# Base, router and expert weights multiplied as plain fp32, with left and right output columns in two halves of TensorE's columns

## The edit

No weight of the third step is split any more. The layer-normed tokens stay fp32 (`x32`, 64 columns for each contraction step). For each step two products are issued: left 256 output columns into partitions 0 to 63 of the sum, right 256 into partitions 64 to 127. The router does the same with even and odd contraction steps, and a fold adds the two. The two halves of a finished chunk are complete results, copied out by VectorE and ScalarE, each stored by its own queue. The products of `keep_warm` among the base pieces are gone; those around the transposes stay.

```diff
-            def from_raw(i, steps):
...
+            def column_halves(c, rows_of, source, opens=False, closes=False):
+
+                for right in range(2):
+                    part = slice(right * HALF_COLS, (right + 1) * HALF_COLS)
+                    ins = pe.matmul(ps[right * NQ:(right + 1) * NQ, BANK["b", c], part], rows_of, source[:, part],
+                                    start=opens, stop=closes)
                 return ins
...
+            def base_piece(i):
+
+                _, c, j = ORDER[i]
                 slot, count = weight_ring(i)
-                pe.wait_ge(x32_ready, 1)
+                own_arrived(j)
                 pe.wait_ge(raw_in[slot], count)
...
+                for k in range(KP):
+                    ins = column_halves(c, x32[:, j * KP + k, :], raw[:, slot, columns(k)],
+                                        closes=i == len(ORDER) - 1 and k == KP - 1)
+                ins.then_inc(w_used, 1)
+
+            def router(kt):
+
+                if kt % AW_KP == 0:
+                    pe.wait_ge(extra_in[kt // AW_KP], 16)
+                if kt % KP == 0:
+                    own_arrived(kt // KP)
+                odd = kt % 2
+                source = extra_raw[kt // AW_KP].rearrange("p (k c) -> p k c", k=AW_KP)[:, kt % AW_KP, :]
+                return pe.matmul(ps[odd * NQ:(odd + 1) * NQ, LORA, 0:AW], x32[:, kt, :], source,
+                                 start=kt < 2, stop=kt >= KT - 2)
...
-                    if i == UNSPLIT:
-                        from_raw(i, range(KP // 2, KP)).then_inc(w_used, 1)
+                    base_piece(i)
+                    if i == FOLD_H_AT:
                         fold_h()
-                    if i + 1 < LAST:
-                        own_pass(i + 1, own_x3, 0)
-                    if i == LAST:
-                        own_pass(i, own_x3, 0, closes=True).then_inc(low_summed, 1)
-                        narrow_low(i).then_inc(w_used, 1)
-                    elif i != UNSPLIT:
-                        own_pass(i, own_x3, 1).then_inc(w_used, 1)
...
-                    if UNSPLIT + 1 < i < ADD_LORA_AT:
-
-                        keep_warm(2, OWN_TURN[0], own_att(0), att[:, 0:4, :, :].rearrange("p k h t -> p (k h t)"))
...
+            def store_out_right(c):
+
+                summed, rows, target = out_part(c, 1)
+                act.wait_ge(*out_closed(c))
+                act.activation(rows, summed, ACT.Copy).then_inc(out_right, 1)
+                act.wait_ge(out_right, c + 1)
+                act.dma_start(target, rows).then_inc(stored, 16)
...
+            def store_out_left(c):
+
+                summed, rows, _ = out_part(c, 0)
+                dve.wait_ge(*out_closed(c))
+                dve.tensor_copy(rows, summed).then_inc(out_left, 1)
```

More of the change, by code:

```diff
@@ L63 @@
 AT = {piece: i for i, piece in enumerate(ORDER)}
-HALVED = AT["o", CH - 1, 2], AT["o", CH - 1, 3], AT["b", OUT_CH - 1, 2], AT["b", OUT_CH - 1, 3]
+HALVED = AT["o", CH - 1, 2], AT["o", CH - 1, 3]
 HURRY = {i: n for n, i in enumerate(HALVED)}
@@ L69 @@
 MOMENTS_LATE = (2, 2, 4)
-TURN_HW_AT, SPLIT_HW_AT, ADD_LORA_AT = (AT["b", 0, 0] + late for late in (3, 4, 4))
-UNSPLIT = AT["b", 0, 0]
-LAST = AT["b", OUT_CH - 1, PIECES - 1]
+FOLD_H_AT, TURN_HW_AT, ADD_LORA_AT = (AT["b", 0, 0] + late for late in (0, 2, 3))
+FIRST_B = AT["b", 0, 0]
+HALF_COLS = COLS // 2
 CHUNKS = [(s, g) for g in range(GROUPS) for s in "kqv"] + [("o", c) for c in range(CH)] + [("b", c) for c in range(OUT_CH)]
@@ L105, in perceiver_layer @@
         xT = sb("xT", [P, KT, T, 2], f32r)
-        own3 = xT[:, :, :, :].rearrange("p k t h -> p (k t h)")[:, 0:KT * P].rearrange(
-            "p (k h t) -> p k h t", k=KT, h=2)
         att = sb("att", [P, KT, 2, NQ], f32r)
@@ L116, in perceiver_layer @@
         flat = work[:, :, :].rearrange("p a n -> p (a n)")
-        expert_bs = sb("expert_bs", [P, 2, DOUT], f32r)
-        aw = sb("aw", [P, KT, 2, AW], f32r)
         OB_ROW, BASE_BIAS_ROW = NQ, NQ + 32
@@ L157, in perceiver_layer @@
         h = work[0:NQ, 7, TILES * NQ:TILES * NQ + EXPERTS * RANK]
-        hwT = sb("hwT", [P, 2, NQ], f32r)
+        hwT = sb("hwT", [P, NQ])
         routing = work[0:NQ, 7, TILES * NQ + EXPERTS * RANK:COLS]
@@ L163, in perceiver_layer @@
         route_max, top2_sum, top2_inv = (routing[:, 7 * EXPERTS + n:7 * EXPERTS + n + 1] for n in range(3))
-        h_parts = work[:, 6, 0:2 * AW]
-        x32 = work[:, 5, 0:KP * NQ].rearrange("p (k t) -> p k t", k=KP)
+        h_parts = work[:, 6, 0:AW]
+        x32 = sb("x32", [P, KT, NQ])
         ps = ctx.enter_context(nc.psum_tensor("ps", [P, 8, COLS], fp32))
@@ L194, in perceiver_layer @@
         xn_turned, xT_hi_ready, xT_ready = sem("xn_turned"), sem("xT_hi_ready"), sem("xT_ready")
-        x32_ready, low_summed = sem("x32_ready"), sem("low_summed")
-        extra_hi_ready, extra_ready, lora_done = sem("extra_hi_ready"), sem("extra_ready"), sem("lora_done")
+        x32_even, x32_odd, lora_done = sem("x32_even"), sem("x32_odd"), sem("lora_done")
         w_hi_ready, w_ready, w_used = sem("w_hi_ready"), sem("w_ready"), sem("w_used")
@@ L207, in perceiver_layer @@
         x2_added, own_affine = sem("x2_added"), sem("own_affine")
-        low_ready = sem("low_ready")
         h_parts_stored, h_folded, h_ready = sem("h_parts_stored"), sem("h_folded"), sem("h_ready")
@@ L212, in perceiver_layer @@
         hw_turned, hwT_ready = sem("hw_turned"), sem("hwT_ready")
-        out_summed, out_ready = sem("out_summed"), sem("out_ready")
+        out_summed, out_left, out_right = sem("out_summed"), sem("out_left"), sem("out_right")
         stored = sem("stored")
@@ L219, in columns, with out_part, out_closed @@
             return slice(n * COLS, (n + 1) * COLS)
-        def out_parts(c):
-            return (slice(0, COLS),) if c < OUT_CH - 1 else (slice(0, COLS // 2), slice(COLS // 2, COLS))
+        def out_part(c, right):
+            rows = slice(NQ, P) if right else slice(0, NQ)
+            start = c * COLS + right * HALF_COLS
+            return ps[rows, BANK["b", c], right * HALF_COLS:(right + 1) * HALF_COLS], \
+                x[rows, start:start + HALF_COLS], out[:, start:start + HALF_COLS]
+        def out_closed(c):
+            return (out_summed, c + 1) if c < OUT_CH - 1 else (w_used, len(ORDER))
         def ring(r):
@@ L234, in weight_ring @@
             return ring(CTX_PIECES + i)
[L236 to L245, removed]
         @block.sync
@@ L259, in _ @@
                 before = r - RING
-                if before == CTX_PIECES + UNSPLIT:
-                    sp.wait_ge(w_used, UNSPLIT + 1)
+                if before >= CTX_PIECES + FIRST_B:
+                    sp.wait_ge(w_used, before - CTX_PIECES + 1)
                 elif before >= CTX_PIECES:
-                    sp.wait_ge(w_ready, splits(before - CTX_PIECES))
+                    sp.wait_ge(w_ready, before - CTX_PIECES + 1)
                 elif before >= 0:
@@ L282, in _ @@
             for c in range(OUT_CH):
[L283 to L286, removed]
+                _, source_rows, target = out_part(c, 0)
+                sp.wait_ge(out_left, c + 1)
+                sp.dma_start(target, source_rows).then_inc(stored, 16)
+            sp.wait_ge(stored, 16 * 2 * OUT_CH)
         @block.gpsimd
@@ L363, in split, with keep_own @@
                 act.activation(w[:, i % SLOTS, 0, part], raw[:, slot, part], ACT.Copy).then_inc(w_hi_ready, 1)
[L365 to L374, removed]
+            def keep_own(n):
+                act.wait_ge(xn_turned, 4 + n + 1)
+                act.activation(x32[:, 4 * n:4 * n + 4, :],
+                               ps[:, OWN_TURN[n], 0:4 * NQ].rearrange("p (k t) -> p k t", k=4), ACT.Copy)\
+                   .then_inc(x32_even, 1)
             def store_o(c):
@@ L423, in store_h_parts @@
                 act.wait_ge(lora_done, 1)
-                act.activation(h_parts, ps[:, LORA, 0:2 * AW], ACT.Copy).then_inc(h_parts_stored, 1)
+                act.activation(h_parts, ps[:, LORA, 0:AW], ACT.Copy).then_inc(h_parts_stored, 1)
             def store_h():
                 act.activation(h, ps[0:NQ, H_BANK, 0:EXPERTS * RANK], ACT.Copy).then_inc(h_ready, 1)
[L430 to L435, removed]
             def store_k(g):
@@ L532, in _ @@
                 after.setdefault(last_piece("o", c) + late, []).append((store_o, c))
-            first_b = AT["b", 0, 0]
-            for i in range(3, len(ORDER)):
+            for i in range(3, FIRST_B):
                 if i in HURRY:
                     split_first_half(i)
-                if i != UNSPLIT:
-                    split(i)
+                split(i)
                 for step, g in after.get(i, ()):
                     step(g)
[L541 to L561, removed]
+            for step, g in after.get(FIRST_B, ()):
+                step(g)
+            store_o(CH - 1)
+            load_table(ACT.Sqrt)
+            ln_root(3)
+            for c in range(2, CH):
+                normalise_own(c)
```

(131 more changed lines are left out.)

## The computation

```python
x = x + fake_quant(layernorm(x)) @ fake_quant(ctx)
x = x + attention(layernorm(x))              # 32 heads of 64, qkv (2048 x 6144), output (2048 x 2048)
y = layernorm(x)
logits = y @ W_router.T                      # 8 experts
combine = top-2 of softmax(logits), rescaled to sum to 1, placed in (n, 8)
h = einsum('nd,erd->ner', y, A)              # rank 16, so 128 columns
expert = einsum('ner,eor->no', h * combine, B) * 2
x = x + y @ W_base.T + b_base + expert
```

## Where the time went without the edit

| | us |
|---|---|
| median of 3 runs | 297.86 |
| lowest, highest | 296.85, 298.34 |
| profiled execution, its time | 297.49 |
| profiled execution, span of its slowest core | 295.7 |
| spans of the eight cores | 292.8 to 295.7 |

### Its profile

The page is one execution under the profiler, slowest core; times in us unless marked ns, Lnnn a source line. Parts: engine busy times, 40 slices in busy tenths (PEclk is TensorE's granted clock), DMA queues, the critical chain, the costliest instruction groups (busy, mean ns, idle before and its releaser), DMA issues.

```text
span 295.7 us, 2972 instructions; the slowest of 8 cores (292.8 to 295.7 us)
## 1 busy us (share of the span) xinstructions
PE 252.7 (85%) x1087; PEld 178.3 (60%) x1087; DVE 219.2 (74%) x207; ACT 202.1 (68%) x208; POOL 12.0 (4%) x31
## 2 busy tenths in 40 slices
PE   0005999699989999899998999989999879799995
PEld 0003343247758888678886788867866534446673
DVE  1333263579978967889868898688978888879995
ACT  2365754226698794977939878398797585669963
POOL 8300000021000000000000000000000000000000
PEclk9999999999989988999889998899989999999989
DMA  7999999999999999999999999999999999999951
GB/s 182 310 330 340 352 333 354 342 344 341 347 338 309 328 331 339 345 349 338 357 347 342 346 335 324 329 324 348 338 348 339 346 317 339 319 339 346 338 204 38
DMA packets 13718, 95.46 MB, mean 323 GB/s; under 512 B 1720, under 2 KB 1864, under 8 KB 2312
## 3 DMA queue, kind: packets, MB, share of 16 engines
q1 hardware_dynamic: 13488, 95.23, 95.5%
q10 hardware_dynamic: 152, 0.02, 0.1%
q0 software_dynamic: 64, 0.01, 0.0%
HBM read 95.00 MB, written 0.26 MB: 322 GB/s over the span
## 4 chain that ended last, share of the span: by engine, by line
PE 47%; DMA 38%; DVE 9%; ACT 4%; issue 1%; SPq 0%; DVEq 0%; ACTq 0%
DMA raw<-ow_pieces 20%; PE ps L947 19%; DMA raw<-ctx_pieces 18%; PE ps L952 10%; PE ps L979 7%; DVE w L644 7%; ACT w L363 3%; PE ps L874 2%; PE ps L1001 1%; PE ps L1063 1%; PE ps L1051 1%; PE ps L1128 1%; ACT ctx_space L345 1%; PE ps L915 1%; PE ps L880 1%
## 5 line engine op out<-in xcount | busy, mean ns | idle before, releaser
L644 DVE TENSOR_TENSOR w<-raw,w 128x2048 fp32r<-128x2048 f32 (+1 forms) x71 | 157.1, 2228 | 25.3 <-ACT w L363 24.7
L363 ACT ACTIVATE w<-raw 128x2048 fp32r<-128x2048 f32 (+1 forms) x71 | 131.3, 1865 | 21.7 <-DMA raw<-ow_pieces 11.4
L947 PE MATMUL ps<-w,xT 128*128 128x512 f32 x256 | 69.7, 417 | 0.0
L947 PEld LDWEIGHTS ps<-w,xT 128*128 128x128 f32 x256 | 51.3, 205 | 9.8 <-issue 0.4
L979 PE MATMUL ps<-w,xT 128*128 128x512 f32 x180 | 48.6, 412 | 4.5 <-DVE w L644 3.9
L979 PEld LDWEIGHTS ps<-w,xT 128*128 128x128 f32 x180 | 33.0, 193 | 16.5 <-DVE w L644 9.1
L979 PE MATMUL ps<-w,att 128*128 128x512 f32 x120 | 33.1, 413 | 5.8 <-DVE w L644 5.5
L952 PE MATMUL ps<-w,xT 128*128 128x512 f32 x128 | 37.5, 417 | 0.0
L345 ACT ACTIVATE ctx_space<-raw,quant,inv_s 128x2048 uint8<-128x2048 f32 x8 | 16.8, 2100 | 25.1 <-DMA raw<-ctx_pieces 21.3
L979 PEld LDWEIGHTS ps<-w,att 128*128 128x128 f32 x120 | 21.6, 192 | 18.2 <-DVE w L644 10.1
L952 PEld LDWEIGHTS ps<-w,xT 128*128 128x128 f32 x128 | 26.3, 207 | 6.2 <-DVE w L644 1.1
(11 more groups left out here) (146 smaller groups left out, 199.8 us busy)
## 6 DMA issues: line engine op xcount, KB each, us to landing
raw<-qkv_pieces SPq DMA_DIRECT2D x48, 1024.0 KB, 15.9
raw<-ctx_pieces SPq DMA_DIRECT2D x16, 1024.0 KB, 17.1
raw<-ow_pieces SPq DMA_DIRECT2D x16, 1024.0 KB, 12.4
raw<-base_pieces SPq DMA_DIRECT2D x8, 1024.0 KB, 12.6
ctx_space<-aw_pieces SPq DMA_DIRECT2D x2, 544.0 KB, 8.2
x<-x_in SPq DMA_DIRECT2D x1, 1024.0 KB, 6.6
ctx_space<-expert_b_in SPq DMA_DIRECT2D x1, 512.0 KB, 9.1
out<-x SPq DMA_DIRECT2D x1, 128.0 KB, 2.3
```

The lines of the kernel that those rows point to most:

```text
L363: act.activation(w[:, i % SLOTS, 0, part], raw[:, slot, part], ACT.Copy).then_inc(w_hi_ready, 1)
L644: dve.tensor_tensor(w[:, i % SLOTS, 1, part], raw[:, slot, part], w[:, i % SLOTS, 0, part].bitcast(fp32), ALU.subtract).then_inc(w_ready, 1)
L947: pe.matmul(rows, lhs(j * KP + k, part), w[:, slot, 0, columns(k)], start=j == 0 and k == 0 and part == 0, stop=False)
```

## Expected

Bound by TensorE's work, with landing plus products (289.5 us) close: from 269.6 us, router 3, pieces 14.9, fold, turn and expert products 1.7, hand-over 1 give 290.2 us; 297.86 less 2.3 is 295.5 us, range 293.9 to 299.0.

## Timing with the edit

Run time went down by 0.84%.

| | before | after |
|---|---|---|
| median time, us (8 runs each) | 297.64 | 295.12 |
| lowest, highest | 296.85, 298.34 | 294.40, 296.94 |
| profiled execution: span of the slowest core | 295.7 | 293.2 |

The ratio after to before is 0.9916, 95% interval 0.9900 to 0.9933: 2.5 us less.

A forecast was written before the change was run, and what follows sets the result against it.

The forecast's parts named there:

- The two halves overlap, at about 1.86 us a piece: Third step's base pieces: products in different array halves work at the same time, 1.86 us a piece, otherwise 3.72 or more.
- The slower case that was named: Halves run one after the other: eight pieces 29.8 us, router 4.4, time about 312 us; slower by over 0.5% given 0.22.
- the router: TensorE term before the base pieces: 32 records, 4.4 us of weight loads alone, about 3 us in pairs.
- The last landing stays at 287.6 us: Last base piece's load: requested under the same conditions, so it still lands at about 287.6 us.
- the limit of landing plus products: End of the third step: last landing at 287.6 us plus 1.9 us of products gives 289.5 us.
- TensorE's own work ends at 290.2 us: Third step from 269.6 us: TensorE's summed terms end at 290.2 us, 2.0 us earlier than 292.25 us.
- the pieces: TensorE term for the third step's base products: eight pieces, 14.9 us with overlap.
- the fold, turn and expert products: TensorE term in the third step beside router and base pieces: about 1.7 us.
- the hand-over of the routing: Waits of TensorE in the third step for the routing: about 1 us.
- Before, two limits lay close together: End of the kernel before: TensorE's work to 292.25 us, and the last landing at about 287.6 us plus what follows it.
- Weight loads might not hide: Short products' weight loads, if not hidden, give back most of the gain and leave about 297.5 us.

## Looking back

### Why the prediction was right, and where a step missed

The main cause of the 2.5 us: once nothing is split, the time from the landing of the last base piece to TensorE's last product is 2.0 us in the mean over the cores where it was 4.5 us, and the landing stayed where it was (286.9 us against 286.6 us in the mean). The last products ended 2.1 us earlier in the mean (288.9 against 291.1 us). Copying the last halves saved a further 0.3 us (0.45 us in place of 0.78 us from the last product to the end of VectorE's last instruction), and the stores 0.1 us. With three quarters of the last piece's products left out, this time fell by another 1.30 us on every core, and the kernel took 2.2 us less; with the same products left out of the second piece, the time stayed at landing plus products on seven cores, and the kernel was no faster.

In the kernel before, the 4.5 us held ScalarE's and VectorE's split of the last piece, half by half, and the products that wait for it. It was this split, and not TensorE, that six of the eight cores were waiting for at their end.

Point by point:

- **The two halves overlap, at about 1.86 us a piece.** Right. A piece took 1.73 us where TensorE ran through and 1.95 us where it started from a wait. With both products of a step put in the same half of the array, and nothing else changed in them, a piece took 3.45 us and the kernel 309.3 us, 10.8 us more than the kernel before on the same chip (0.4 us of it a copy that had to wait for the other). The slower case that was named, no overlap and 14 us more, was of this kind but too high: it took 3.72 us a piece and no overlap in the router either, whose products stayed in two halves here. The Trainium skill, TensorEngine Tiling (Array Packing), Key Properties, says that different tiles can load weights and multiply in parallel; the trace agrees, by 108 ns a record against 216 ns.
- **The last landing stays at 287.6 us, as the loads are requested under the same conditions.** Right within the spread: 285.4 to 288.2 us over the cores after, 285.1 to 287.6 us before. On the slowest core it was 288.2 us, so the limit of landing plus products, put at 289.5 us, came out at 290.1 us.
- **TensorE's own work ends at 290.2 us and is the later limit.** This step missed, and it was luck that the number met the measured end, 290.1 us. TensorE waited 1.54 and 0.71 us for the last two pieces, so its work alone would have ended near 290.1 - 2.25 = 287.9 us. The terms set too high were the router (3 us, measured 2.0 us), the pieces (14.9 us; six at 1.73 us and the last two at 1.95 us make 14.3 us), the fold, turn and expert products (1.7 us, measured about 1.2 us) and the hand-over of the routing (1 us, measured none: the routing result was there 1.1 us before TensorE came to turn it). The landing, on this core 0.6 us later than forecast, is what set the end. With the router's products put in one half of the array, which slowed it by 1.7 us, the ratio to the kernel before stayed at 0.9916, which a TensorE-bound kernel would not have done.
- **Before, two limits lay close together: TensorE's work, and the landing with what follows it.** Right, but a third was not seen: VectorE's splits. From landing to last product the eight cores took 4.19 to 4.83 us. On six of them the last two products waited 0.24 to 0.51 us for VectorE's low part; on three of these VectorE was itself 0.2 to 0.6 us late from the piece before. Only two cores ended on TensorE's own work (4.63 and 4.83 us), at a granted clock of 0.81 to 0.88 from 282 to 288 us. The slowest core was one of them, so the prediction's reading of its chain was right, but it held for few cores. With 3.5 us of TensorE's work taken out of the kernel before, it became 0.5% slower (on its slowest core the granted clock fell to 0.50 in the new waits), and no core came below 4.19 us, the three with the clock at 1.00 included. So less work for TensorE alone could give at most 0.4 us on the slowest core, and unsplit products without the overlap lose 10.8 us: the gain needs both parts.
- **Weight loads might not hide.** They did. 32 loads of 137 ns are 4.4 us, and the router's 32 records took 2.0 us.

### What to carry to other kernels

In a stage fed by DMA to its end, count what must still happen after the last byte has landed, on every core and on every engine; here that stretch was worth its full length, and work ahead of it nothing where there was slack. Narrow products (64 columns of weights) that go in turn to two halves of the array cost half (108 ns a record in place of 216 ns). In this kernel that made a piece in plain fp32 (1.73 to 1.95 us) as cheap for TensorE as one split into two fp32r parts (about 1.8 us at full clock), without the copies on the other engines. Do not thin out an engine's work in front of its last wait without looking at the clock that it is granted after the gap.

### What the runs showed of the hardware that was not expected

- The lower clock came back with less work. In the kernel before with 3.5 us of TensorE's work left out, products of 128x512 came 0.44 us apart after waits of 1.75 and 0.89 us, at a granted clock of 0.50; later on the same core, at 1.00, they came 0.23 us apart. In the kernel after with 1.3 us left out, one core waited 3.2 us and then ran at 0.50, its last two pieces taking 6.55 us. In the kernel after itself, a wait of 1.54 us left the clock at 1.00 on the slowest core.
- Records of a product in one half of the array show the same duration whether or not the other half works (379 ns is the median in both kernels), while their pace differs by a factor of two.
- The last piece's landing trails the traffic: on the slowest core after, the load of the last 1 MB took 12.6 us from its request, and the DMA engines were busy for 0.22 of their time from 285.5 to 287.2 us and for 0.05 from there to 288.1 us. Why the last part comes so thinly was not tested.
